# SyncE fetches one edge column of each of the chunks 1 to 5 of a graph kernel row by row, with source rows from registers

## What was changed

For each of the chunks 1 to 5, GpSimd fetches one column less. SyncE fetches that column, the chunk's last, with 128 DMAs of one row each. It first copies the column's source numbers from `src_i` (one in each partition) into one partition (`row_i`), then loads 16 of them at a time into registers, and issues a DMA from the row that each register names. The rows of chunk 1 come ahead of the first load of destination rows; those of chunk c+1 (c from 1 to 4) come after the states of chunk c-1 are stored. VectorE waits for both kinds of fetches.

```diff
--- before.py
+++ after.py
@@ -64,6 +64,11 @@
          (0, 4, 0, 0, 0, 0, 0, 0, 4, 0, 0, 0),
          (0,) * 12, (0,) * 12]
 SCATTER_COL = 62
+
+
+ROW_COLS = (0, 1, 1, 1, 1, 1)
+ROW_AT = [sum(ROW_COLS[:c]) for c in range(C + 1)]
+LOADS = 16
 K, R = 4, 16
 KR = K * R
 SW = KR + 2 * K
@@ -288,6 +293,7 @@
 
         src_i = sb("src_i", [Q, EP], I32)
         dst_i = sb("dst_i", [Q, EP], I32)
+        row_i = sb("row_i", [ROW_AT[C], Q], I32)
         dst_f = sb("dst_f", [Q, EP])
         quo_i = sb("quo_i", [Q, EP], I32)
         quo_f = sb("quo_f", [Q, EP])
@@ -354,6 +360,8 @@
         zd_in = [sem(f"zd_in{c}") for c in range(FILLS)]
         zd_free = sem("zd_free")
         zs_in = [sem(f"zs_in{c}") for c in range(C)]
+        row_in = [sem(f"row_in{c}") for c in range(C)]
+        row_i_in = sem("row_i_in")
         exp_in, exp_done = sem("exp_in"), sem("exp_done")
         zd_copied, zd_used = sem("zd_copied"), sem("zd_used")
         fill_done, scan_done = sem("fill_done"), sem("scan_done")
@@ -470,6 +478,11 @@
             sp.dma_start(zd_v.rearrange("p (a f) -> p a f", f=ZERO), zeros.to_broadcast([Q, ZEROS, ZERO])).then_inc(zero_stored, 16)
             for k in range(TOP):
                 sp.dma_start(y_v[P:128, k, :, :], zeros[0:128 - P, :, 0:D].to_broadcast([128 - P, T, D])).then_inc(pad_stored, 16)
+            sp.wait_ge(src_in, EDGE_INC)
+            for c in range(C):
+                for n in range(ROW_COLS[c]):
+                    u, col = ROW_AT[c] + n, AT[c + 1] - ROW_COLS[c] + n
+                    sp.dma_start(row_i[u:u + 1, :], src_i[:, col:col + 1], allow_slow_non_contiguous=True).then_inc(row_i_in, 16)
             sp.wait_ge(bias_split, 1)
             for n in range(3):
                 sp.dma_start(bias3[n:n + 1, :], bias_parts[:, n, :]).then_inc(bias_in, 16)
@@ -480,9 +493,25 @@
                     sp.wait_ge(last_ready, 3)
                 sp.wait_ge(state_ready, c + 1)
                 if c == C - 2:
-                    sp.wait_ge(zs_in[C - 1], 16 * SIZES[C - 1])
+                    sp.wait_ge(zs_in[C - 1], 16 * (SIZES[C - 1] - ROW_COLS[C - 1]))
+                    sp.wait_ge(row_in[C - 1], 16 * Q * ROW_COLS[C - 1])
                 sp.dma_start(st_v[:, AT[c] * SW:AT[c + 1] * SW], edge_buf[0:Q, c % 2, 0:SIZES[c] * SW]).then_inc(state_stored[c], 16)
 
+            row_regs = [sp.alloc_register(f"sp_row{k}") for k in range(LOADS)]
+
+            def fetch_rows(c):
+
+                for n in range(ROW_COLS[c]):
+                    u, col = ROW_AT[c] + n, SIZES[c] - ROW_COLS[c] + n
+                    for p in range(0, Q, LOADS):
+                        sp.load(row_regs, row_i[u:u + 1, p:p + LOADS])
+                        for k in range(LOADS):
+                            r = sp.snap(row_regs[k], min_val=0, max_val=N - 1)
+                            sp.dma_start(slot[c % 2][p + k:p + k + 1, col, 0:KR], zu_dram[bass.ds(r, 1), :]).then_inc(row_in[c], 16)
+
+            sp.wait_ge(hot_used, HCH)
+            sp.wait_ge(row_i_in, 16 * ROW_AT[C])
+            fetch_rows(1)
             for c in range(C):
                 if c:
                     sp.wait_ge(zd_free, c)
@@ -491,6 +520,9 @@
                                  zd_v[:, FILL_AT[c] * KR:FILL_AT[c + 1] * KR]).then_inc(zd_in[c], 16)
                 if c >= 1:
                     store_states(c - 1)
+                    if c + 1 < C:
+                        sp.wait_ge(state_stored[c - 1], 16)
+                        fetch_rows(c + 1)
             sp.wait_ge(zd_free, C)
             store_states(C - 1)
             for n in range(NQ):
@@ -567,10 +599,10 @@
                     in_=zu_sb[:, t, :], in_offset=None, bounds_check=E - 1, oob_is_err=False).then_inc(zd_scattered, 16)
             gather(0, SCATTER_COL, SIZES[0])
             pool.wait_ge(hot_used, HCH)
-            gather(1, 0, SIZES[1])
+            gather(1, 0, SIZES[1] - ROW_COLS[1])
             for c in range(2, C):
                 pool.wait_ge(state_stored[c - 2], 16)
-                gather(c, 0, SIZES[c])
+                gather(c, 0, SIZES[c] - ROW_COLS[c])
 
             pool.wait_ge(flat_done, 1)
             gp.tensor_copy(last_st[:, :, KR // 2:KR].rearrange("p j (k r) -> p j k r", r=R),
@@ -1443,7 +1475,9 @@
                 if c == C - 1:
                     dm_ = last_dm.rearrange("p k j -> p j k")
                 lo_ = we_ = logit[:, :, 0:n].rearrange("p k j -> p j k")
-                dve.wait_ge(zs_in[c], 16 * n)
+                dve.wait_ge(zs_in[c], 16 * (n - ROW_COLS[c]))
+                if ROW_COLS[c]:
+                    dve.wait_ge(row_in[c], 16 * Q * ROW_COLS[c])
                 for i, (o, w) in enumerate(pieces_of(c)):
                     u = PIECE_AT[c] + i
                     dve.wait_ge(zd_copied, u + 1)
```

## What the kernel has to compute

```python
ZU = einsum('nd,kdr->knr', Z, U)               # K=4 heads, R=16: 64 floats for each node
zs, zd = ZU[:, src, :], ZU[:, dst, :]          # one row of 256 bytes for each edge and side
logits = (zs * zd).sum(-1) / 4
exp_l = exp(logits - segment_max(logits, dst)[:, dst])
alpha = exp_l / (segment_sum(exp_l, dst)[:, dst] + 1e-16)
agg = segment_sum(alpha[..., None] * zs, dst)  # then a small dense update; attention and experts follow
```

## Baseline

| | us |
|---|---|
| median of 3 runs | 905.95 (898.36 to 908.57) |
| profiled execution: time | 911.14 |
| profiled execution: span | 909.3 |
| PE busy | 527.2 (58%) |
| VectorE (DVE) busy | 609.5 (67%) |
| ScalarE (ACT) busy | 234.7 (26%) |
| GpSimd (POOL) busy | 577.3 (63%) |
| chain that ended last: POOL, issue, DVE, PE | 50%, 20%, 11%, 11% |

### Its profile

The page is one execution under the profiler, slowest core; times in us unless marked ns, Lnnn a source line. Parts: engine busy times, 40 slices in busy tenths (PEclk is TensorE's granted clock), DMA queues, the critical chain, the costliest instruction groups (busy, mean ns, idle before and its releaser), DMA issues.

```text
span 909.3 us, 9083 instructions
## 1 busy us (share of the span) xinstructions
PE 527.2 (58%) x2445; PEld 371.1 (41%) x2446; DVE 609.5 (67%) x1602; ACT 234.7 (26%) x522; POOL 577.3 (63%) x608
## 2 busy tenths in 40 slices
PE   8857658446760465736710277703796278888840
PEld 8847633212320234413410144602475166666630
DVE  5799954598971896849930899895468933333317
ACT  2306002031110410131000300411398133343314
POOL 1077777777777777777777777732710567777740
PEclk8555556666775575655675557866595589999985
DMA  7189110414321414114411314121174022323339
GB/s 171 29 317 397 42 25 24 148 27 147 139 51 26 147 26 164 27 26 147 163 26 26 117 52 163 26 105 45 30 233 149 1 81 94 98 93 94 98 118 360
DMA packets 46012, 96.70 MB, mean 106 GB/s; under 512 B 16680, under 2 KB 30201, under 8 KB 44570
## 3 DMA queue, kind: packets, MB, share of 16 engines
q1 hardware_dynamic: 21846, 65.38, 19.7%
q0 software_dynamic: 20384, 29.24, 13.0%
q10 hardware_dynamic: 3748, 1.70, 0.7%
HBM read 52.71 MB, written 44.52 MB: 107 GB/s over the span
## 4 chain that ended last, share of the span: by engine, by line
POOL 50%; issue 20%; DVE 11%; PE 11%; DMA 5%; ACT 2%; POOLq 0%; SPq 0%; DVEq 0%
POOL edge_buf L550 40%; POOL expert_rows L615 4%; POOL zd_rows L565 3%; DMA xn_grad<-xn_table,in_row 2%; PE bank L888 2%; POOL xn_grad L603 2%; PE bank L1063 2%; DVE edge_buf L1480 2%; PE bank L879 2%; PE bank L1130 1%; PE bank L1140 1%; PE bank L1081 1%; PE bank L1027 1%; DVE acc L1735 1%; DVE acc L1738 1%
## 5 line engine op out<-in xcount | busy, mean ns | idle before, releaser
L550 POOL DMA_INDIRECT edge_buf<-zu_table,src_i x416 | 393.8, 947 | 126.8 <-issue 126.8
L962 PE MATMUL bank<-wkv,xT 128*125 128x512 f32 x100 | 77.6, 920 | 91.4 <-DVE hbuf L1341 90.2
L1005 PE MATMUL bank<-w_sb,hbuf 128*125 128x256 f32 x100 | 43.0, 572 | 92.2 <-DVE acc L1358 92.2
L1450 DVE TENSOR_TENSOR zd_buf<-bank,edge_buf 128x512 f32<-128x512 f32 (+1 forms) x54 | 33.7, 667 | 83.6 <-DMA edge_buf<-zu_table,src_i 81.7
L1699 DVE TENSOR_TENSOR zd_buf<-bank,hbuf 128x256 f32<-128x256 f32 x56 | 23.8, 424 | 79.5 <-PE bank L1140 79.5
L1480 DVE TENSOR_TENSOR_SCAN edge_buf<-bank,s_last,edge_buf 128x84 f32<-128x84 f32 (+1 forms) x272 | 74.3, 352 | 0.0
L1409 DVE TENSOR_TENSOR_SCAN zd_buf<-bank,z_last,zd_buf 128x84 f32<-128x84 f32 (+1 forms) x256 | 73.3, 364 | 0.0
L615 POOL DMA_INDIRECT expert_rows<-zd_buf,out_row x56 | 57.1, 1019 | 23.9 <-issue 14.6
L962 PEld LDWEIGHTS bank<-wkv,xT 128*125 128x125 f32 x100 | 24.2, 267 | 114.7 <-DVE hbuf L1341 91.6
L603 POOL DMA_INDIRECT xn_grad<-xn_table,in_row x56 | 55.1, 984 | 21.3 <-issue 16.1
L705 ACT ACTIVATE bank<-zd_buf 128x512 f32<-128x512 f32 (+1 forms) x54 | 31.1, 584 | 141.4 <-DVE zd_buf L1450 94.3
(11 more groups left out here) (384 smaller groups left out, 1143.2 us busy)
## 6 DMA issues: line engine op xcount, KB each, us to landing
zd_rows<-hbuf SPq DMA_DIRECT2D x1, 13312.0 KB, 47.5
edge_states<-edge_buf SPq DMA_DIRECT2D x4, 3024.0 KB, 10.3
zd_buf<-zd_rows SPq DMA_DIRECT2D x4, 2688.0 KB, 9.3
edge_buf<-zu_table,src_i POOLq DMA_INDIRECT x416, 2.4
edge_buf<-expert_rows SPq DMA_DIRECT2D x4, 1280.0 KB, 9.8
acc<-in_x SPq DMA_DIRECT2D x5, 560.0 KB
xn_table<-edge_buf SPq DMA_DIRECT2D x5, 560.0 KB
out<-acc SPq DMA_DIRECT2D x5, 560.0 KB
```

The costliest lines, as they stand in the source:

```text
L550: gp.indirect_dma_start(out=slot[c % 2][:, j, 0:KR], out_offset=None, in_=zu_dram, in_offset=bass.IndirectOffsetOnAxis(ap=src_i[:, AT[c] + ...
L962: mm(bank[t % 2][0:P, :], xT[:, c, t * P:(t + 1) * P], wkv[:, c, :], start=c == 0, stop=False)
L1005: mm(y_psum, hT[:, g % 2, m, u * P:(u + 1) * P], w2_sb[:, m, :], start=m == 0, stop=False)
L1450: v.tensor_tensor(zd[:, o:o + w, :], zd_piece[u % 2][0:Q, 0:w * KR].rearrange("p (j f) -> p j f", f=KR), st[:, o - z0:o - z0 + w, 0:KR], A ...
```

## On the chip

Slower: a run takes 4.8% more time than it did.

| | before | after |
|---|---|---|
| median of 4 runs, us | 905.58 (898.36 to 908.57) | 947.88 (947.26 to 950.35) |
| ratio, 95% interval | | 1.048 [1.0435, 1.0525] |
| profiled span, us | 909.3 | 946.4 |
| chain: POOL, DVE, SPq, PE | 50%, 11%, 0%, 11% | 33%, 16%, 10%, 10% |

What follows compares the result with a forecast made beforehand. GpSimd's issue of gathers was taken to bound the kernel until near 573 us, then VectorE; chunk 5's rows, arriving near 629 us, 22 us late, moved the end by about +22 us to 928 us, range 900 to 960 us.

Steps and rivals of the forecast that it cites:

- Ahead of chunk 0's destination load: On SyncE, chunk 1's rows shift all of chunk 0 by 54 us; chunk 2's gathers wait about 17 us for the slot.
- Ahead of chunk 5: On SyncE, chunk 5's rows start at 573 us and arrive near 629 us, 22 us after VectorE began chunk 5 before.
- The saving: On GpSimd, four removed gathers of chunks 1 to 4 lie on the path, 1.25 us each, 5 us.
- The floor of a row: On SyncE, 0.26 us for the shortest DMA plus 0.04 us between issues: 0.30 us a row, 38 us a column.
- The register work: On SyncE, loading registers and forming the address, estimated at 0.12 us a row on top, making 54 us a column.
- this direction: On SyncE, the steep slower case: at 0.5 us a row both terms grow, for over 40 us.
- The prediction's own sum: Slot delay of about 17 us at chunk 2; chunk 5's rows from 573 us, 54 us issuing, 2 us landing: 629 us.
- The other way out: On SyncE, register work hides behind the issue, a column costs 38 to 40 us, 3 to 5 us stay saved: 902 us.

## Review

### Why the prediction was right, and which term was too small

The kernel got slower by 42 us (905.58 to 947.88 us, ratio 1.048 [1.0435, 1.0525]). The main cause is that SyncE works its queue in order and needs 63 us for the 128 one-row DMAs of a column, and that this block stands ahead of work that others need at two places. The forecast was 928 us in a range of 900 to 960 us, 22 us slower where 42 were measured.

**Direction and mechanism: right.** The prediction named both places.

- Ahead of chunk 0's destination load. The load was issued at 221.8 instead of 160.2 us, chunk 0's states were stored 62 us later, and GpSimd stood 26.7 us for the slot before chunk 2. With chunk 1's rows moved behind that load, and all 640 DMAs kept, the wait was gone and the kernel took 919.1 us.
- Ahead of chunk 5. Its rows can go out only when chunk 3's states are stored; they took from 580 to 644 us, and VectorE, done with chunk 4 at 624.7 us, stood 20.1 us. With chunk 5's column given back to GpSimd the kernel took 923.5 us.

With both undone it took 900.2 us (ratio to before 0.9927 [0.9887, 0.9968]). So the extra DMAs do no harm by their number or their size: 512 of them, off the path, left the saving of the gathers whole.

**The saving: right, and small.** A gather holds GpSimd for 1.25 us, and the prediction counted the four gathers of chunks 1 to 4, 5 us. The kernel with both places cleared was 0.3 to 1.1% faster than before, 3 to 10 us. In the change as made the delays are larger than that by far.

**The floor of a row: right.** The prediction took 0.26 us for the shortest DMA on SyncE and 0.04 us between two, 38 us a column. With the same DMAs from rows fixed in the program, a column took 37.6 to 38.5 us, and the kernel 901.7 us.

**The register work: too small, and this is the step that missed.** The prediction put 0.12 us a row on top of the floor for loading registers and forming the address together, 54 us a column. It had no row for this term. A column took 63.3 us, 0.49 us a row, so the register work is 0.20 us a row. It has two parts. A load of 16 registers holds the queue for 1.23 us, 9.8 us for the 8 of a column: with the loads kept and 15 of 16 rows fixed, a column took 48 us and the kernel 914.5 us. The address from a register takes 0.13 us for every row: the change's further 15 us a column, over the 120 rows that were fixed there. So the term came out at the size of the second part alone, and the whole of the loads was missing from it; that it met the second part so nearly is luck, as nothing measured stood behind it. The prediction had named this direction: at 0.5 us a row both delays grow, for over 40 us. That is what happened. The Trainium skill ("DMA: Bandwidth & Descriptors", section "Latency and other measured facts") puts the floor of a `tensor_load` at about 600 ns; the trace shows 1.13 to 1.25 us for one that fills 16 registers, above that floor.

**Why 9 us in a column became 20 us in the end.** The 128 DMAs of a column count twice in the chain: once as chunk 0's delay, which GpSimd hands on to chunks 2 to 4 and so to chunk 3's states, and again behind those states as chunk 5's rows. The prediction's own sum, with 63 instead of 54 us, has a delay of 26 instead of 17 us at the slot, and chunk 5's rows at 573 + 9 + 63 + 2 = 647 us instead of 629; the trace has VectorE take up chunk 5 at 644.8 us, 39.9 us later than before. With the row fetches placed as in the change and only made cheaper, the times lie as the sum says. A column of 38 us (rows fixed in the program) gave 901.7 and, in a second kernel of the same kind, 898.3 us; by the sum chunk 5's rows come at 597 us, in time, and the kernel takes 901 us. A column of 48 us gave 914.5 us; by the sum there is a delay of 11 us at the slot, chunk 5's rows come at 617 us, 10 us late, and the kernel takes 916 us. A column of 63 us gave 947.9 us; by the sum 647 us, 40 us late, 946 us. So a column of 38 us cost nothing, and from 48 to 63 us each microsecond of it cost about two.

**One reading was 2 us off.** The prediction counted the lateness of chunk 5's rows from 607 us as the time at which VectorE began chunk 5 before. The trace has it begin chunk 5 at 604.93 us; the piece at 607.01 us is a later step of the same chunk. From 604.93 us its own rows at 629 us would be 24 us late, not 22.

**The other way out, a time of 902 us, didn't come about** because its condition, a column in 38 to 40 us, didn't hold. In the two runs where a column did take 38 us the times were 898.3 and 901.7 us.

Left open: the profiled spans differ by 37.1 us where chunk 5 is taken up 39.9 us later, and the medians differ by 42.3 us. The profiled execution of before took 911.14 us, 5.6 us over its median, which covers the 5.2 us between medians and spans. The other 2.8 us lie at the end: from VectorE's last wait for the sums read back to the end of the kernel took 264.6 us before and 261.6 us after. The code there is the same, and in the six other traces this stretch took 260.9 to 263.8 us, a spread as large as the difference. Why it varies wasn't traced. TensorE's mean granted clock was 0.678 before and 0.661 after, with 527.2 and 530.0 us busy, too little to be a rival to the two waits.

### What to carry to other kernels

An engine queue that looks idle isn't free: before giving it a block of small work, list what stands behind the block in that queue and when it is needed, and place the block behind what is needed first. Here one call moved behind one load gave back 29 us. Price a DMA whose address comes from a register by the whole row of instructions, load and move included (0.49 us here, against 0.30 us for a fixed one), and set it against what it replaces: one column cost SyncE 63 us and saved GpSimd 1.25 us. And where a delay passes through a slot to a later stage that has the same block again, the same microsecond counts twice.

### What the runs showed of the hardware

- A load of 16 registers from SBUF took SyncE 1.23 us, and the DMAs issued before it didn't hide it: seven of them, with the addresses that they feed, lengthened a stretch of 128 DMAs from 38 to 48 us.
- A one-row DMA of 256 bytes from a fixed address held SyncE for 0.30 us all told (0.25 us by its own row). With its row from a register it needed 0.42 us, 0.12 to 0.13 us more, though its own row reads 0.225 us: two short instructions (44 and 29 ns) and the gaps around them come on top.
- 512 such DMAs beside GpSimd's gathers left these at 1.25 us each (946 ns busy, against 947 ns before) and cost nothing measurable.
